# Reordering the preparation of an attention and expert layer, and the banks of its first expert units

## The diff under test

GpSimd's normalisation of tokens moves to VectorE, between its statistics. TensorE, VectorE and ScalarE take their preparation in another order: all three bias exponentials run in a row, and the copy of the bias sums stands ahead of the second part of the keys. Head 0's bias is stored by three transfers of one row each and read back ahead of the first key rows; the other heads' bias is stored later. The second layer's weights are loaded right behind the first layer's. Expert units 1, 3 and 5 use banks 2 and 3, the others banks 5 and 6, with two buffers each for `th` and `gsig`; the second layer is issued in four pieces of two products. The last two units move by one head, expert 0's first split goes to GpSimd, and the warm-up products change in number and place.

```diff
+    EARLY_PAIR = [1, 3, 5]
...
-        th = sb("th", [P, 512])
-        gsig = sb("gsig", [P, 512])
+        th = sb("th", [P, 2, 512])
+        gsig = sb("gsig", [P, 2, 512])
...
-        WARM_UP = 18
-        RB = REL // 512
+        WARM_UP = 28
...
+        def unit_banks(u):
+            return (2, 3) if u in EARLY_PAIR else (B_GATE, B_UP)
+
+        def unit_before(u):
+            return max((v for v in range(u) if unit_banks(v) == unit_banks(u)), default=None)
+
         def gate(pe, u):
             pe.wait_ge(s_wl, u // 2 + 1)
             pe.wait_ge(s_xl, 1)
-            if u:
-                pe.wait_ge(s_gs, u)
-            first_layer(B_GATE, u // 2, slice(u % 2 * P, u % 2 * P + P), s_g)
+            if unit_before(u) is not None:
+                pe.wait_ge(s_gs, unit_before(u) + 1)
+            elif unit_banks(u)[0] == 2:
+                pe.wait_ge(s_vc, KT // 4)
+            first_layer(unit_banks(u)[0], u // 2, slice(u % 2 * P, u % 2 * P + P), s_g)
 
         def up(pe, u):
-            if u:
-                pe.wait_ge(s_y, u)
-            first_layer(B_UP, u // 2, slice(I + u % 2 * P, I + u % 2 * P + P), s_u)
+            if unit_before(u) is not None:
+                pe.wait_ge(s_y, unit_before(u) + 1)
+            first_layer(unit_banks(u)[1], u // 2, slice(I + u % 2 * P, I + u % 2 * P + P), s_u)
 
         def tanh(act, u):
             act.wait_ge(s_g, u + 1)
-            if u:
-                act.wait_ge(s_gs, u)
-            nc.scalar.activation(th[:, :], ps[:, B_GATE, :], ACT.Tanh, scale=0.5).then_inc(s_th, 1)
+            if u >= 2:
+                act.wait_ge(s_gs, u - 1)
+            nc.scalar.activation(th[:, u % 2, :], ps[:, unit_banks(u)[0], :], ACT.Tanh, scale=0.5).then_inc(s_th, 1)
 
         def gate_sigmoid(dve, u):
 
             dve.wait_ge(s_th, u + 1)
-            if u:
-                dve.wait_ge(s_y, u)
-            nc.vector.scalar_tensor_tensor(out=gsig[:, :], in0=th[:, :], scalar=1.0, in1=ps[:, B_GATE, :],
-                                           op0=ALU.add, op1=ALU.mult).then_inc(s_gs, 1)
+            if u >= 2:
+                dve.wait_ge(s_y, u - 1)
+            nc.vector.scalar_tensor_tensor(out=gsig[:, u % 2, :], in0=th[:, u % 2, :], scalar=1.0,
+                                           in1=ps[:, unit_banks(u)[0], :], op0=ALU.add, op1=ALU.mult).then_inc(s_gs, 1)
 
         def times_up(dve, u):
             dve.wait_ge(s_gs, u + 1)
             dve.wait_ge(s_u, u + 1)
             if u >= YU_BUF:
-                dve.wait_ge(s_dn, 2 * ((u - YU_BUF) // 2 + 1))
-            nc.vector.scalar_tensor_tensor(out=yu[:, u % YU_BUF, :], in0=gsig[:, :], scalar=0.5, in1=ps[:, B_UP, :],
-                                           op0=ALU.mult, op1=ALU.mult).then_inc(s_y, 1)
-
-        def down(pe, e, half):
-            if half == 0:
+                dve.wait_ge(s_dn, QT * ((u - YU_BUF) // 2 + 1))
+            nc.vector.scalar_tensor_tensor(out=yu[:, u % YU_BUF, :], in0=gsig[:, u % 2, :], scalar=0.5,
+                                           in1=ps[:, unit_banks(u)[1], :], op0=ALU.mult, op1=ALU.mult).then_inc(s_y, 1)
+
+        def down(pe, e, t):
+            if t == 0:
                 pe.wait_ge(s_y, 2 * e + 2)
                 if e:
                     pe.wait_ge(s_wd, e)
                 else:
                     pe.wait_ge(s_w2, 16)
                     pe.wait_ge(s_dv, 2)
-            for t in (2 * half, 2 * half + 1):
-                for i in range(2):
-                    mm = nc.tensor.matmul(ps[:, B_FFN, t * P:(t + 1) * P], yu[:, (2 * e + i) % YU_BUF, t * P:(t + 1) * P],
-                                          w2s[:, e, i, :], start=(i == 0), stop=(i == 1))
+            for i in range(2):
+                mm = nc.tensor.matmul(ps[:, B_FFN, t * P:(t + 1) * P], yu[:, (2 * e + i) % YU_BUF, t * P:(t + 1) * P],
+                                      w2s[:, e, i, :], start=(i == 0), stop=(i == 1))
             mm.then_inc(s_dn, 1)
 
...
-        FILL = [0, 1, 2, 3, 4, 5, 7]
-        FIRST = [(-1, 0, 0, 0, 0)] + [(k, 0, 0, 0, 0) for k in FILL]
-        LATER_HEADS = [0, 1, 3, 4, 6, 7, 8, 9]
+        FIRST = [(-1, 0, 0, 1, 1)] + [(k, 0, 0, 0, 0) for k in range(1, T_LAG)]
+        LATER_HEADS = [0, 1, 3, 4, 6, 7, 9, 10]
         LATER = [(T_LAG + 3 + QT * i, 1, 1, 1, 2) for i in LATER_HEADS]
         GATE_AT, UP_AT, TANH_AT, SILU_AT, TIMES_AT = zip(
             *((k, *(k + lag for lag in lags)) for k, *lags in FIRST + LATER))
-        DOWN_AT = [(TIMES_AT[2 * e + 1] + 1, TIMES_AT[2 * e + 1] + (3 if 2 * e >= len(FIRST) else 2)) for e in range(E)]
-        WEIGHT_AT = [b for _, b in DOWN_AT]
+        DOWN_AT = [tuple(TIMES_AT[2 * e + 1] + lag for lag in ((1, 3, 4, 5) if 2 * e >= len(FIRST) else (1, 1, 2, 2)))
+                   for e in range(E)]
+        WEIGHT_AT = [tiles[-1] for tiles in DOWN_AT]
...
+                def store_bias(sp, heads, done):
+                    dst = bias_dram.rearrange("h (n c) -> h n c", c=512)[heads]
+                    for n in range(RB):
+                        part_n = bias_h[n * HCOL + heads.start:n * HCOL + heads.stop, :]
+                        sp.dma_start(dst[:, n, :], part_n).then_inc(done, 16)
...
+                sp.dma_start(w2s[:, :, :, :], w2T).then_inc(s_w2, 16)
...
                 sp.wait_ge(s_bc, 1)
-                sp.dma_start(bias_dram.rearrange("h (n c) -> n h c", c=512), bias_h[:, :]).then_inc(s_bst, 16)
+                store_bias(sp, slice(0, 1), s_bs0)
                 sp.wait_ge(s_p2, 1)
                 load_first_q(1)
                 sp.wait_ge(s_p3, 1)
                 load_first_q(2)
+                sp.wait_ge(s_bs0, 16 * RB)
+                load_bias(sp, 0)
                 sp.wait_ge(s_p3, G)
                 for m in range(NPART):
                     sp.dma_start(ks[m * RPART:(m + 1) * RPART, 0, :], parts_k[0:HD, :, :]).then_inc(s_rl[0], 16)
-                sp.wait_ge(s_bst, 16)
-                load_bias(sp, 0)
+                sp.dma_start(k_parts.rearrange("h d n t -> (h d) n t"), parts_k[:, :, :]).then_inc(s_pst, 16)
                 store_q(1)
                 store_q(2)
-                sp.dma_start(k_parts.rearrange("h d n t -> (h d) n t"), parts_k[:, :, :]).then_inc(s_pst, 16)
-                sp.dma_start(w2s[:, :, :, :], w2T).then_inc(s_w2, 16)
+                store_bias(sp, slice(1, HCOL), s_bst)
...
+                sp.wait_ge(s_bst, 16 * RB)
                 load_bias(sp, 1)
...
-                for g in range(G):
-                    normalise_tokens(g)
...
+                w1_high(pool, nc.gpsimd.tensor_copy, 0)
+                w1_rest(pool, 0)
                 nc.gpsimd.memset(vu[:, :, :, :], 0.0).then_inc(s_vz, 1)
...
-                for e in range(4):
+                for e in range(1, 4):
...
+                warm_up(WARM_UP)
                 turn_tokens(0)
-                pe.wait_ge(s_bd, 2)
-                bias_sums(0)
+                warm_up(6)
                 turn_tokens(1)
                 pe.wait_ge(s_win, 16)
                 project(0)
                 turn_tokens(2)
+                pe.wait_ge(s_bd, 2)
+                bias_sums(0)
                 project(1)
+                project(2)
                 bias_sums(1)
-                project(2)
                 bias_sums(2)
...
-                pe.wait_ge(s_p3, 1)
-                warm_up()
...
+                        pe.wait_ge(s_y, EARLY_PAIR[-1] + 1)
...
+                def normalise_tokens(g):
+                    dve.wait_ge(s_rstd, g + 1)
+                    for t in range(4 * g, 4 * g + 4):
+                        nc.vector.tensor_scalar(xn[:, t, :], x_tok(t), mv[:, t, 0:1], rstd[:, t:t + 1],
+                                                ALU.subtract, ALU.mult).then_inc(s_xn, 1)
...
+                statistics(0)
+                statistics(1)
+                reciprocals(0)
+                normalise_tokens(0)
+                statistics(2)
+                reciprocals(1)
+                normalise_tokens(1)
+                xT_copy(0)
+                reciprocals(2)
+                normalise_tokens(2)
+                dve.wait_ge(s_mk, 16)
+                nc.vector.tensor_tensor(amp_h[:, :, :], mask[:, :, :],
+                                        bcols[:, 0, :].unsqueeze(2).to_broadcast([HC, NC, HCOL]),
+                                        ALU.mult).then_inc(s_bd, 1)
+                xT_copy(1)
+                first_part(dve, nc.vector.tensor_scalar_mul, 0)
+                xT_copy(2)
+                first_rest(0)
+                first_part(dve, nc.vector.tensor_scalar_mul, 1)
+                first_rest(1)
...
-                gate_sigmoid(dve, 0)
-                times_up(dve, 0)
...
-                bump_exp(0)
-                bump_exp(1)
+                for c in range(NC):
+                    bump_exp(c)
                 second_part(0)
                 first_part(act, nc.scalar.mul, 2)
-                bump_exp(2)
-                second_part(1)
```

(32 more changed lines are left out.)

## The program it belongs to

```python
x = L0_attn_x                                    # (4, 1024, 128)
xn = _layernorm(x, axis=-1)
x = x + attention(xn) + experts(xn)

# attention, 16 heads of 8 channels
k, v, q = jnp.split(xn @ w_in, 3, axis=-1)       # then split by heads
scores = jnp.einsum('bhqd,bhkd->bhqk', q, k) / jnp.sqrt(8.0)
scores = scores + _tisa_bias(amplitudes, sharpness, offsets, s)[None]
attn = jnp.einsum('bhqk,bhkd->bhqd', jax.nn.softmax(scores), v)
a, g = jnp.split(out @ w_gate + b_gate, 2, axis=-1)
return a * jax.nn.sigmoid(g)
# _tisa_bias: for each head a sum over 21 terms of
#   amplitude * exp(-|sharpness| * (distance - offset)**2), read at distance = key - query

# experts, 8 of 128 -> 256 -> 128, the top 2 by router softmax
h = jnp.einsum('td,eid->tei', x, w1)
y = h[..., 256:] * _silu(h[..., :256])
out = jnp.einsum('tei,ehi,te->th', y, w2, combine)
```

## The kernel as it stood

| What | Before |
|---|---|
| median of 3 runs | 208.63 us |
| the profiled execution | 210.03 us |
| its span, slowest core (core 0) | 208.1 us |
| spans of the other cores | 201.0 to 205.3 us |
| busy: TensorE (PE) | 183.3 us (88%) |
| busy: VectorE (DVE) | 164.9 us (79%) |
| busy: ScalarE (ACT) | 144.8 us (70%) |
| busy: GpSimd (POOL) | 138.4 us (66%) |

### Its profile

The page is one execution under the profiler, slowest core; times in us unless marked ns, Lnnn a source line. Parts: engine busy times, 40 slices in busy tenths (PEclk is TensorE's granted clock), DMA queues, the critical chain, the costliest instruction groups (busy, mean ns, idle before and its releaser), DMA issues.

```text
span 208.1 us, 4840 instructions; the slowest of 8 cores (201.0 to 208.1 us)
## 1 busy us (share of the span) xinstructions
PE 183.3 (88%) x1712; PEld 104.5 (50%) x1712; DVE 164.9 (79%) x446; ACT 144.8 (70%) x213; POOL 138.4 (66%) x152
## 2 busy tenths in 40 slices
PE   4339598389998899999999999999999999988993
PEld 4215186158875444554454544456345544444583
DVE  6511868275999999989999899997999899989413
ACT  4691565222223599898998889988799899999710
POOL 8299745321956897869879689786876988940000
PEclk9955969955999999999999999999999999999957
DMA  5950115978936032505424145151324500000001
GB/s 169 247 186 0 30 19 82 283 262 201 214 107 199 11 111 88 168 19 166 124 76 166 30 158 151 50 168 42 144 43 144 175 8 3 0 3 3 0 3 52
DMA packets 7717, 21.35 MB, mean 103 GB/s; under 512 B 1192, under 2 KB 3244, under 8 KB 7564
## 3 DMA queue, kind: packets, MB, share of 16 engines
q1 hardware_dynamic: 7148, 20.71, 34.9%
q10 hardware_dynamic: 544, 0.31, 0.6%
HBM read 19.17 MB, written 1.64 MB: 100 GB/s over the span
## 4 chain that ended last, share of the span: by engine, by line
PE 56%; DVE 20%; DMA 9%; ACT 7%; issue 6%; ACTq 1%; DVEq 0%
PE ps L672 13%; PE ps L657 11%; DVE biased_s L857 10%; PE ps L636 9%; PE ps L248 6%; DMA bias<-bias_rel 3%; DMA bias_rel<-bias_h 3%; DMA mask<-head_mask 3%; PE ps L200 2%; PE ps L201 2%; PE ps L202 2%; DVE yu L235 2%; PE ps L575 2%; DVE z L874 2%; DVE gsig L227 2%
## 5 line engine op out<-in xcount | busy, mean ns | idle before, releaser
L551 POOL TENSOR_TENSOR z<-st,bias 128x512 f32<-128x512 f32 x70 | 88.6, 1285 | 19.9 <-ACT st L994 19.9
L857 DVE CUSTOM_DVE_ANT_0 biased_s<-ps,bias 128x512 f32<-128x512 f32 x128 | 83.0, 686 | 10.4 <-PE ps L636 5.9
L1001 ACT ACTIVATE pT<-z 128x1024 f32<-128x1024 f32 x64 | 67.5, 1065 | 0.6
L994 ACT COPY st<-ps 128x512 f32<-128x512 f32 x70 | 39.7, 590 | 12.5 <-PE ps L657 10.4
L636 PE MATMUL ps<-ks,qs 72*128 72x512 bf16 x128 | 41.9, 390 | 6.8 <-DVE negmax L857 5.7
L672 PE MATMUL ps<-pT,vu 128*32 128x128 f32 x1024 | 41.0, 278 | 0.7 <-ACT oT L981 0.7
L657 PE MATMUL ps<-qs,ks 98*128 98x512 bf16 x128 | 39.0, 384 | 0.8 <-DVE z L874 0.8
L874 DVE TENSOR_TENSOR z<-ps,bias 128x512 f32<-128x512 f32 x58 | 38.7, 685 | 1.1 <-PE ps L657 1.0
L672 PEld LDWEIGHTS ps<-pT,vu 128*32 128x32 f32 x1024 | 24.3, 109 | 21.1 <-issue 16.4
L220 ACT ACTIVATE th<-ps 128x512 f32<-128x512 f32 x16 | 9.6, 597 | 22.3 <-PE ps L202 22.2
L636 PEld LDWEIGHTS ps<-ks,qs 72*128 72x128 bf16 x128 | 11.5, 100 | 24.9 <-DVE negmax L857 16.9
(11 more groups left out here) (109 smaller groups left out, 190.5 us busy)
## 6 DMA issues: line engine op xcount, KB each, us to landing
bias<-bias_rel SPq DMA_DIRECT2D x16, 704.0 KB, 5.8
ks<-k_parts SPq DMA_DIRECT2D x15, 144.0 KB
bias<-w1T SPq DMA_DIRECT2D x4, 512.0 KB, 9.6
qs<-q_parts SPq DMA_DIRECT2D x15, 72.0 KB
w2s<-w2T SPq DMA_DIRECT2D x1, 1024.0 KB, 9.8
k_parts<-parts_k SPq DMA_DIRECT2D x1, 768.0 KB, 8.4
q_parts<-parts_q SPq DMA_DIRECT2D x3, 128.0 KB, 6.6
x_own<-x_q SPq DMA_DIRECT2D x1, 256.0 KB, 3.5
```

Source lines behind the costliest of these rows:

```text
L551: nc.gpsimd.tensor_tensor(z[:, k % Z_BUF, n, :], st[:, at % ST_BUF, :], bias[:, (k // QT) % BIAS_BUF, off:off + Q], ALU.add).then_inc(s_ga, 1)
L857: nc.vector.tensor_tensor_reduce(biased_s[:, n, :], ps[:, n, :], bias[:, h % BIAS_BUF, off:off + 512], -1.0, HIGHEST, ALU.add, ALU.min, ne ...
L994: nc.scalar.copy(st[:, at % ST_BUF, :], ps[:, key_bank(i // 2) + i % 2, :]).then_inc(s_mvd, 1)
L1001: nc.scalar.activation(pT[:, k % PT_BUF, :, :], z[:, k % Z_BUF, :, :], ACT.Exp).then_inc(s_e, 1)
```

## Measured

The kernel now needs 2.0% more time.

The changed kernel takes 213.62 us (median of 4 runs, 212.49 to 214.89) where the kernel before takes 208.64 us: a ratio of 1.0202, 95% interval 1.0135 to 1.0268. By the medians it is slower by 5.0 us; 197.6 us were forecast, with a range of 194.5 to 201.5 us.

A forecast was written before the change was run, and what follows sets the result against it. The prediction took the kernel, where the change acts, as bound by a chain, not an engine: step 0 waits for head 0's bias. 10 + 2.5 - 1.5 = 11 us took 208.6 to 197.6 us, range 194.5 to 201.5 us.

The forecast's parts named there:

- from step 8 on TensorE and VectorE do the same work as before: Main loop from step 8 to its end: the two engines' work unchanged, so no gain or loss entered.
- the store of head 0's bias at 20.7 us: Preparation: exponentials in a row, ending at about 18 us, let this store begin at about 20.7 us, 6.9 us sooner.
- step 0, the first of the main loop, at about 30 us: Start of the main loop: VectorE begins at about 30 us instead of 40.19 us, 10 us gained, all on the path.
- 1.5 us off for the rows and biases of the next heads: Early loop: next heads' inputs needed 10 us sooner, behind stores of keys' parts and other biases; 1.5 us lost.
- The forecast's own rival: First sixteen steps: rows and biases of heads 1 to 4 set the pace, all 10 us lost, 209.5 us; slower given 0.03.
- The kernel before did wait for head 0's bias at step 0: Start of the main loop before the change: its first step waits for that bias, so VectorE starts at 40.19 us.
- The store of three rows: Preparation: storing head 0's bias alone takes an estimated 2.5 us and not 6.10 us.
- the read back, left at 6.49 us: Preparation, after the store: reading head 0's bias back keeps its 6.49 us.
- The 2.5 us for the second pair of banks: Early loop, 40.2 to 50 us before: second banks and earlier second-layer weights fill some idle time, 2.5 us gained.

## Review

### Why the prediction was wrong

The forecast was 197.6 us, faster by 11 us; the kernel took 213.62 us against 208.64, 5.0 us slower (ratio 1.0202, 1.0135 to 1.0268).

**The main cause of the slowdown is the end of the loop, which the forecast left out.** It said that from step 8 on TensorE and VectorE do the same work as before. They do (TensorE 183.4 us busy, 183.3 before), and steps 12 to 60 even take 101.3 us and not 102.5, but the order now ends later. The last two expert units one head later, and the second layer spread over more steps, move the weighting of the last expert from step 52 to step 58; the normalisation of heads 8 to 11 stands behind it, and the weighted values of head 15 wait for the bank that it reads. TensorE pauses (busy 1.70 of 3 us). On two cores whose clock stayed at 1.00 through these products the stretch from the last maximum to the end took 24.1 us, against 21.2 us on seven cores before: 2.9 us for the order alone. On the three slowest cores the clock then fell to 0.50 (1.2 GHz) for 13.7 us, and the stretch took 29.9 to 30.1 us. The slowest core before, whose clock fell for 6.8 us, took 24.3 us. The same delay of the last weighting to step 58, put alone into the kernel before, took it to 215.88 us (ratio 1.0366), with 25.6 to 29.9 us for that stretch. Taking either of the two edits out of the changed kernel gave 209.27 us (units back, 21.4 to 24.4 us for the stretch) and 208.73 us (pieces back, 21.5 to 23.1 us): no slower than the kernel before, but no faster either. For that the next two losses had to go as well.

**The early start came on three cores of eight, because the move of the normalisation to VectorE was priced at nothing.** The forecast put the store of head 0's bias at 20.7 us and step 0, the first of the main loop, at about 30 us. In the profiled execution the three fast cores copied the bias sums at 20.2 to 21.8 us and began step 0 at 31.2 to 32.8 us; the other five copied them at 26.0 to 27.0 us and began at 37.1 to 38.1 us. On these a normalised tile of 0.34 us was recorded with 4.88 us, ending as GpSimd's 3.51 us zeroing of the values tile ended, because the preparation on GpSimd now runs at the same time. Both engines' chains begin within 0.1 us of each other on the cores looked at, fast and slow, and the last tile either gets through between two GpSimd instructions or waits for two of them in turn (1.26 and 3.51 us). The Trainium skill ("SBUF — State Buffer", Who interferes with whom) describes this as an exclusive lock on ports that the two engines share; the trace agrees in that the tile ended 0.08 us behind the zeroing. With GpSimd held back until VectorE was through with its mask product, the four tiles took 1.11 us, step 0 began at 29.3 to 31.4 us on all eight cores and the kernel took 207.43 us (ratio 0.9962), 5 to 6 us less than the changed one. The metric is that of the slowest core, so what three cores won counts for nothing.

**The wait for head 1's bias was seen and sized too low.** The forecast took 1.5 us off for the rows and biases of the next heads. The store that head 0 no longer waits for is waited for by head 1: its last transfer takes 10.23 us on the slowest core, and head 1's bias is read back behind it, so that the way from step 3 to step 4 takes 4.6 to 7.4 us on the eight cores, against 2.7 to 3.0 us before. From the kernel with GpSimd held and the units back, which took 202.28 us (ratio 0.9729), storing the bias of two heads at first and reading the second without waiting for the rest gave 197.81 us (ratio 0.9466): 4.5 us less by the medians, about 5.5 us by the ratios. The forecast's own rival, that the whole early start would be waited away at head 1, did not come true: the three fast cores of the changed kernel began step 4 at 45.2 to 46.3 us, the eight cores before at 51.7 to 55.9 us.

**What held, and what was luck.** The kernel before did wait for head 0's bias at step 0. Three exponentials in a row and a store of one head bring step 0 about 9 us earlier, and with the units back, GpSimd held and two heads stored at first the kernel took 197.81 us (ratio 0.9466, 0.9361 to 0.9571), the forecast time within 0.3 us. But its terms are not those of the forecast. The store of three rows took 2.4 to 2.6 us in the changed kernel, as estimated (2.5), but the read back, left at 6.49 us, took 3.9 to 5.9 us. The bias then lay ready 1.9 to 4.1 us before step 0, and what VectorE did until it began were the router's small steps, five of them recorded with 0.93 to 1.26 us where their like take 0.19 us, while GpSimd splits weights. This link the forecast did not have; that step 0 still came near 30 us is luck. (The two gains ahead of it, 6.9 us from the earlier copy and 3.6 us from the shorter store, also add to 10.5 us and were entered as 10.) No run shortened the router's steps. The first scores, which step 0 needs too, ended only 0.2 to 1.2 us ahead of it, so 1.2 us is an upper estimate of what that alone would win. The 2.5 us for the second pair of banks were too many or were eaten at once: steps 0 to 8 took 23.1 to 24.5 us on the cores of the kernel at 197.81 us (median 23.7) and 23.8 to 25.9 us on those of the kernel before (median 24.9), so the whole first stretch won 1.2 us. Steps 12 to 60 won 0.8 us, forecast at nothing.

### What to carry to other kernels

When a change moves work in a loop by a few steps, follow everything whose place is derived from it to the end, and look there for the buffer that has to be free; six steps in the middle cost up to 6 us in the last 30. Before work is moved from GpSimd to VectorE, look at what GpSimd does in its place at that time: hold the work that is not urgent until the urgent one is through. And where one transfer is cut in two to speed up its first reader, find the second reader: it now waits for the rest. When the longest wait of a chain is shortened, read again what its end waits for: here the next link lay only 2 to 4 us below it.

### What the runs showed that was not expected

- A VectorE instruction whose record starts at 13.63 us was passed over by two GpSimd instructions in turn, the one begun at 13.71 us and the one begun at 14.92 us, and ended only with the second. On core 5 it went the same way although both chains began within 0.04 us of core 6's, where the tile got through. Instructions behind it (the mask product, recorded with 3.53 us and 0.25 us elsewhere) were late with it.
- The same pause of TensorE was followed by a clock of 0.50 for 13.7 us on cores 1, 3 and 7, for 10.2 us on core 4 and for 3.4 us on cores 5 and 6, while on cores 0 and 2 of the same execution it stayed at 1.00 until 1 us before the end or longer. From the last maximum to the end these cores took 29.9 to 30.1, 28.8, 25.6 to 25.8 and 24.1 us: the order costs 2.9 us, the clock up to 6 us more.
- In the changed kernel and in every kernel made from it, step 0 no longer begins when the bias lands but, to within 0.25 us, when VectorE is through with the router's small steps, several recorded with about 1 us (1.26 us the longest) where others of their kind take 0.19 us, while GpSimd splits weights. The bias had landed 1.9 to 4.1 us before in the changed kernel, 2.5 to 4.1 us before in the fastest one.
